# The closing chain of one batch placed half a phase later in a two-layer transformer kernel

**Trace summary.** How to read it: one execution, slowest core, us unless ns; L and a number is a source line. 1 busy time by engine, 2 the same in 40 slices (tenths; PEclk the granted TensorE clock), 3 DMA queues, 4 the chain that set the end, 5 groups by cost and what they waited for, 6 DMA issues and landing times.

```text
span 471.6 us, 9105 instructions
## 1 busy us (share of the span) xinstructions
PE 398.5 (85%) x3376; PEld 163.2 (35%) x3376; DVE 362.5 (77%) x799; ACT 292.7 (62%) x621; POOL 151.0 (32%) x189
## 2 busy tenths in 40 slices
PE   4657989998988999999888888879999889998783
PEld 2323444554444331234434232222323222232361
DVE  5384886787698889966854979998995899956346
ACT  2403667675865577897555456768778557787430
POOL 7602233323435242013333362223130330207025
PEclk9965999998999899999999599999999989999976
DMA  3664421330141022103110013100311000000000
GB/s 93 112 112 93 100 48 45 93 83 2 21 118 35 3 68 69 36 1 80 36 35 2 1 38 99 35 1 2 81 33 36 1 3 23 2 1 2 22 1 23
DMA packets 25280, 19.91 MB, mean 42 GB/s; under 512 B 4418, under 2 KB 24532, under 8 KB 25236
## 3 DMA queue, kind: packets, MB, share of 16 engines
q1 hardware_dynamic: 24276, 16.97, 15.3%
q0 software_dynamic: 960, 2.36, 2.0%
HBM read 3.59 MB, written 1.05 MB: 10 GB/s over the span
## 4 chain that ended last, share of the span: by engine, by line
PE 47%; DVE 31%; ACT 10%; issue 5%; POOL 4%; DMA 2%; POOLq 0%; SPq 0%; DVEq 0%; ACTq 0%
DVE row_max L1095 19%; PE heads_bank L1001 14%; PE bank_dve L939 9%; ACT probs L1360 6%; PE bank_act L913 4%; PE bank_act L807 3%; PE bank_act L837 2%; PE bank_dve L776 2%; PE bank_act L771 2%; PE bank_dve L954 2%; PE bank_dve L984 2%; DMA q_stack<-max_rows 2%; PE bank_act L829 1%; PE bank_act L954 1%; DVE max_parts L1102 1%
## 5 line engine op out<-in xcount | busy, mean ns | idle before, releaser
L1095 DVE TENSOR_REDUCE row_max<-bank_dve 128x1 f32<-128x512 f32 (+2 forms) x448 | 267.7, 645 | 58.0 <-PE bank_dve L954 35.1
L1360 ACT ACTIVATE probs<-bank_act 128x512 f32<-128x512 f32 (+1 forms) x448 | 224.6, 576 | 91.6 <-PE bank_act L954 50.3
L939 PE MATMUL bank_dve<-k_stack,q_stack 62*128 62x512 bf16 (+3 forms) x512 | 151.0, 359 | 28.2 <-DVE row_max L1095 18.9
L913 PE MATMUL bank_act<-q_stack,k_stack 64*128 64x512 bf16 (+3 forms) x512 | 129.6, 349 | 6.5 <-issue 2.9
L1001 PE MATMUL heads_bank<-probs,v_ones 128*18 128x512 f32 (+3 forms) x1024 | 117.6, 530 | 0.5 <-ACT probs L1360 0.2
L939 PEld LDWEIGHTS bank_dve<-k_stack,q_stack 62*128 62x128 bf16 x512 | 39.6, 95 | 166.1 <-DVE row_max L1095 137.5
L954 PE MATMUL bank_dve<-mask_qk,pick 64*128 64x64 bf16 (+1 forms) x384 | 42.9, 207 | 0.0
L913 PEld LDWEIGHTS bank_act<-q_stack,k_stack 64*128 64x128 bf16 x512 | 33.6, 94 | 25.7 <-ACT probs L1360 10.9
L954 PE MATMUL bank_act<-mask_kq,pick 64*128 64x64 bf16 (+1 forms) x384 | 41.3, 204 | 0.0
L954 PEld LDWEIGHTS bank_dve<-mask_qk,pick 64*128 64x128 bf16 x384 | 31.8, 100 | 5.8 <-issue 1.7
L954 PEld LDWEIGHTS bank_act<-mask_kq,pick 64*128 64x128 bf16 x384 | 29.7, 97 | 8.1 <-issue 1.6
(11 more groups left out here) (228 smaller groups left out, 451.8 us busy)
## 6 DMA issues: line engine op xcount, KB each, us to landing
k_stack<-parts_k SPq DMA_DIRECT2D x36, 128.0 KB, 3.0
q_stack<-parts_q SPq DMA_DIRECT2D x36, 128.0 KB, 2.4
x_normed<-in_L_attn_x_dram SPq DMA_DIRECT2D x4, 256.0 KB, 4.3
x_added<-in_L_attn_x_dram SPq DMA_DIRECT2D x4, 256.0 KB, 3.4
q_stack<-max_rows SPq DMA_DIRECT2D x64, 4.0 KB
k_stack<-minus_ones SPq DMA_DIRECT2D x6, 128.0 KB, 3.4
q_stack<-parts_q SPq DMA_DIRECT2D x12, 64.0 KB, 3.2
k_stack<-parts_k POOLq DMA_DIRECT2D x12, 64.0 KB, 3.0
```

Source lines behind the costliest of these rows:

```text
L913: return pe.matmul(bank_of(("E", slot, t))[:, k * width:(k + 1) * width], k_stack[n][lo:lo + ROWS, pair, kb * P:(kb + 1) * P], q_stack[n][ ...
L939: return pe.matmul(bank_of(("M", slot, u))[:, k * width:(k + 1) * width], q_stack[n][lo:lo + MAX_ROW, pair, qb * P:(qb + 1) * P], k_stack[ ...
L1095: dve.tensor_reduce(to, scores, AX_X, ALU.max).then_inc(dve_read, 1)
L1360: act.activation(probs[slot % P_RING][:, begin:begin + len(js) * width], act_bank(use)[:, 0:len(js) * width], ACT.Exp).then_inc(act_read, 1)
```

**Starting point.**

| what | value |
|---|---|
| measured, median of 3 runs | 473.95 us (472.02 to 474.18) |
| the profiled execution | 473.47 us, its span 471.6 us |
| TensorE busy | 398.5 us (85%) |
| VectorE busy | 362.5 us (77%) |
| ScalarE busy | 292.7 us (62%) |
| GpSimd busy | 151.0 us (32%) |
| chain of waits that ended last, by engine | TensorE 47%, VectorE 31%, ScalarE 10% |
| its costliest line | the row maxima on VectorE, 19% |

**Computes.**

```python
x = x + causal_attn(layernorm(x))          # layer 0, latent weights merged
ln = layernorm(x)
x = x + ln @ int4(kernel) + bias + ln @ a @ b
x = x + circulant_attn(layernorm(x))       # layer 1, full attention, output map wo
h = jnp.square(jax.nn.relu(layernorm(x) @ W_fc.T))
y = h @ W_proj.T
# five steps: reset = mem > 1; mem = 0.9*mem + y - reset; spike = mem > 1
x = x + sum(spikes) / 5
```

**Modification.** Chain "e" of batch 0 keeps its steps, their distances and their instructions. All of its places grow by 8 slots, half a phase: they lay at 66.9 to 79.6, inside phase (0,3) (slots 64 to 79), and lie at 74.9 to 87.6, across the second half of that phase and the first half of (1,1) (slots 80 to 95). Chains "e" of batches 1 and 2 stay at 98.9 to 111.6 and 114.9 to 127.6.

```diff
 for _n in range(BATCHES - 1):
-    SIDE_AT[("e", _n)] = {_k: _v + PHASE_SLOTS * (PHASES.index((1, _n)) + 1) for _k, _v in E_STEPS.items()}
+    _from = PHASE_SLOTS * (PHASES.index((1, _n)) + 1) + (8 if _n == 0 else 0)
+    SIDE_AT[("e", _n)] = {_k: _v + _from for _k, _v in E_STEPS.items()}
```

**Estimate beforehand.** No engine was taken to bound the whole stretch; copies behind the turn steps set the pace. A 5.6 us gain, an even middle and a 5.5 us loss nearly cancel, leaving some 1.5 us won: 472.5 us, range 466 to 479 us.

**Effect.** Faster: a run takes 1.2% less time than it did.

The changed kernel took 467.69 us (median of 4 runs, 466.39 to 469.33) beside 473.12 us for the kernel before on the same chip: a ratio of 0.9881, 95% interval 0.9848 to 0.9913. On another chip it took 468.07 us beside 473.97 us, a ratio of 0.9882 (0.9824 to 0.9940). The first profiled execution took 469.33 us, with a span of 467.5 us. The ratios in this document come from all runs, with their intervals, and are not the quotient of the two medians.

What follows compares the result with a forecast made beforehand.

Steps and rivals of the forecast that it cites:

- Its three terms: Slots 66.9 to 74.9 win 5.6 us, slots 74.9 to 82 come out even, slots 82.5 to 87.6 lose 5.5 us.
- The slow end of about 479 us: In its new place the recurrence costs 5.5 us plus about 3 us of waits, while the front's gain is lost later.
- The gain of the front: Slots 66.9 to 74.9, which the front leaves, fall from 3.72 us to about 3.0 us each, winning 5.6 us.
- the next slots come out even: Slots 74.9 to 82 lose the recurrence and get the front; the two were taken as even.
- The price of the recurrence: In slots 82.5 to 87.6, eight VectorE operations of 128x512 at up to 0.69 us each cost 5.5 us.
- Some 3 us of waits for the chain of batch 3: At add 84.2 and norm 85.6 the moved recurrence meets that chain on GpSimd and VectorE, costing about 3 us in waits.
- the collision of the two norms: The front ran beside the norm of batch 2; parting them was to bring part of some 1.5 us.
- its 1.5 us: What remains once the larger terms nearly cancel: two norms no longer colliding and perhaps the clock drop, some 1.5 us won.
- the fall to 0.57: At the recurrence's old place VectorE is full and the granted clock is 0.57; undoing this drop was perhaps part of 1.5 us.

**Why the prediction held in its range and missed in its middle.**

The prediction was 472.5 us, between 466 and 479 us, with 0.38 on faster; the kernel took 467.7 us, 1.2% less than before. The main cause of the gain is the place of the chain's front (output map, norm, feed-forward, drive). With the recurrence of batch 0 left out of both kernels (one VectorE operation writes that batch's result in its place), moving the front by eight slots took the kernel from 467.64 to 461.5 us, 6.1 us less. With the recurrence moved alone it took 473.7 us beside 473.84 us. Stretches are told below by slots; their ends are the starts of a small ScalarE copy that recurs every four slots, a milepost that every trace has.

That the sum came out within its range is in part luck. Its three terms, a gain of 5.6 us, nothing, and a loss of 5.5 us, measured 11.9 us, a loss of 1.9 us and a loss of 7.5 us in the executions of the two kernels with the least low clock there, so that errors of 6.3, 1.9 and 2.0 us largely cancelled. The slow end of about 479 us does not follow from its own terms: 5.5 and 3 us on 474 us make 482.5 us.

**The gain of the front was mis-sized.** The step said that slots 66.9 to 74.9, which the front leaves, would win 5.6 us, by a pace of 3.0 us a slot. Slots 66.5 to 74.5 went from 32.88 to 21.02 us, 2.63 us a slot, so 11.9 us. The average of 3.72 us over 24 slots hid that these eight took 4.1 us each. TensorE's busy time in them fell from 27.91 to 17.89 us, so 10.0 of the 11.9 us go with the front's own matmuls; VectorE's fell only from 20.08 to 18.34 us. What this cost VectorE shows in its waits between those mileposts, first in the kernel before and then in an execution of the changed kernel (engine and line, what it waited for, us in total, times, longest):

```profile
DVE row_max L1095 <- PE bank_dve L954: 7.4, 8, 2.6
DVE inv_sum L1111 <- PE bank_dve L984: 2.5, 1, 2.5
DVE row_max L1095 <- PE bank_dve L939: 1.5, 2, 1.1
DVE x L1169 <- PE bank_dve L776: 0.5, 1, 0.5
DVE x L1186 <- PE bank_dve L776: 0.3, 1, 0.3
```

```profile
DVE row_max L1096 <- PE bank_dve L955: 1.1, 2, 0.9
DVE x L1170 <- PE bank_dve L777: 0.5, 1, 0.5
DVE row_max L1096 <- PE bank_dve L940: 0.3, 1, 0.3
```

VectorE waited 12.2 us for TensorE in the old place of the front, and 1.9 us once it was gone. With the feed-forward and what follows it moved, but not the output map and norm, the kernel took 470.93 us beside 473.97 us (a ratio of 0.9946, 0.9911 to 0.9980, where the whole move has 0.988): the feed-forward is roughly half of the gain. The interval is wide, and in the one traced execution slots 66.5 to 90.5 took 90.3 us, no less than in the kernel before.

**That the next slots come out even was wrong.** The forecast put the front's cost there against the recurrence that left, at nothing. Slots 74.5 to 82.5 lost the recurrence and got the front, and went from 31.24 us to between 33.13 and 35.38 us in four executions, not to the same. Without the recurrence and without the front they take 24.22 us, as the kernel with the recurrence alone moved shows. So the front costs 8.9 us here (33.13 less 24.22, both at a granted clock of 1.00), against 11.9 us in its old place at the same clock. The 8.9 us are the best of the four executions; in the others the clock there was 0.95 or 0.90, and the front cost 10.5 to 11.2 us. The waits of VectorE for the two stretches at 1.00, without and with the front:

```profile
DVE row_max L1096 <- PE bank_dve L940: 2.1, 3, 1.0
```

```profile
DVE row_max L1096 <- PE bank_dve L940: 7.7, 11, 1.7
```

It adds 5.6 us of waiting for TensorE where it added 10.3 us before (in the three executions at a lower clock VectorE waited 9.3 to 10.3 us here). In these slots the scores for the maxima are already those of layer 1, whole rows of 512 and no masks, and VectorE has 22 us of work in eight slots instead of 18; so more of the front's TensorE time may pass while VectorE works. That the larger VectorE work is what covers it is a reading; no run changed it alone. TensorE's own waits speak for another cause beside it. In slots 66.5 to 74.5 it waited for the norms of two chains on GpSimd in the kernel before, and for one in the changed kernel:

```profile
PE bank_act L771 <- POOL normed_m L637: 1.7, 1, 1.7
PE bank_act L771 <- POOL normed_e L637: 1.0, 1, 1.0
```

```profile
PE bank_act L772 <- POOL normed_m L638: 0.9, 1, 0.9
```

That is 2.7 us against 0.9, and in the front's new place, in the execution at 1.00, no such wait is listed. So 1.8 of the 3.0 us between 11.9 and 8.9 can be these waits; most of the rest is TensorE's busy time, to which the front adds 10.0 us in the old place and 9.0 in the new one (30.54 less 21.53).

**The price of the recurrence was near, a little low.** Eight operations of 0.69 us made 5.5 us. With its count it costs 7.0 us in the old place (31.24 against 24.22), 7.5 us in the new one (33.42 against 25.94), and 6.2 us of the whole kernel when left out. What was right is that the change only moves it from one full stretch of VectorE to another. Some 3 us of waits for the chain of batch 3 were feared; the recurrence costs only 0.5 us more in its new place.

**Undoing the collision of the two norms did not by itself make the kernel faster.** The prediction counted it among its 1.5 us. With the norms and the linear map of batch 2 moved out of the way instead, and the front left, the kernel took 472.63 us beside 473.84 us, a ratio of 1.0005 (0.9965 to 1.0044). TensorE still waited 2.0 us there for the norm of the front, and 2.7 us for both norms in the kernel before, so the meeting cost it little. But slots 66.5 to 74.5 became 1.4 to 3.0 us shorter (31.50 us, against 32.88 and 34.50), and the slots that the norm steps went to 3.9 us longer, so what the meeting alone costs is not shown.

**The clock.** The sum said that the fall to 0.57 might be won back. It was not: the granted clock is 0.81 to 0.90 in slots 82.5 to 90.5, where the recurrence now lies. In the old place little was to be won, as far as two executions tell: the kernel before takes 31.24 us there at a granted clock of 0.84 as at 0.89, with VectorE the fuller engine. In a stretch with more TensorE than VectorE work it does cost: the front's old stretch took 32.88 us at 1.00 and 34.50 us at 0.95. It fell there in one of the two traced executions of the kernel before, and in none of the four of the changed kernel.

By the stretches at their least low clock the touched slots thus win 3.0 us by the front and lose 0.5 us by the recurrence, 2.5 us net (90.06 to 87.56 us), and 2.8 us by the means of two and four executions. What stays open is the rest of the 5.6 us that the ratio of 0.9881 stands for (4.1 to 7.2 us by its interval). The time behind slot 122.5 is 41.4 to 42.0 us before and 40.6 to 40.9 us after, with a granted clock of 0.81 and 0.85 against 0.88. It goes with the front's place: in all six traced executions (of the kernel before and of edits of it) with the front, or a part of it, in its old place this time is 41.3 to 42.0 us, and in all five with the whole front moved (the changed kernel, and once without the recurrence) 40.5 to 40.9 us. The instructions there are the same, and why the clock differs so far behind the change is not shown. Another 1.6 us lie ahead of the change in these few traces. They are taken for chance: with the same instructions up to there, ten traced executions of these kernels reached slot 66.5 after 220.8 to 224.6 us, and the two of the kernel before happen to be the longest. Over 33 executions of the kernel before and 8 of the changed one the mean granted clock was 0.935 and 0.949; that goes along with shorter times, and which of the two brings the other is not settled.

**What to carry to other kernels.**

Price a movable block by what its slots take with and without it in each place: the same front cost 11.9 us in eight slots with 18 us of VectorE work and two norms to wait for, and 8.9 us in eight slots with 22 us, both at full clock. Look at the pace between close mileposts; an average over 24 slots hid eight slots at 4.1 us. The recurrence, work for the engine that was nearly full in both places, cost 7.0 and 7.5 us, so here only the other part of the chain was worth placing.

**What the runs showed of the hardware that was not expected.**

One kernel's time between two neighbouring mileposts repeats to 0.02 us in most stretches (20 of 31 over four executions of the changed kernel). It differs by 1.4 to 2.3 us where the granted clock fell in one execution and not in another (slots 74.5 to 78.5 took 13.71 us at 1.00 and 15.96 us at 0.79). The recorded durations of VectorE overlap: in the kernel before, two steps of the recurrence and a row maximum between them, listed at 0.68 us each, start 0.60 us apart (timeline of VectorE: start, us, instruction).

```profile
258.21 0.68 DVE L1196 SCALAR_TENSOR_TENSOR decayed<-drive 128x512 f32<-128x512 f32 x1
258.81 0.68 DVE L1095 TENSOR_REDUCE row_max<-bank_dve 128x1 f32<-128x512 f32 x1
259.41 0.68 DVE L1205 SCALAR_TENSOR_TENSOR membrane<-drive,decayed 128x512 f32<-128x512 f32 x1
```

The Trainium skill (VectorE: DVE Perf Modes, section on the TRN2 errata) gives (N + 151) / 0.96 ns for the addition of fp32 operands, 691 ns for 512 columns. The additions of this size in the trace of the kernel before take 692 ns by their own records, which agrees. The spacing of 0.60 us above says that a row of operations of this size is cheaper than the sum of their records.
